# One in nine edge groups of a graph layer reads its table rows with matmuls of a compared source list

### What does this kernel compute?

```python
h = jnp.maximum(_layernorm(x), 0.0)                       # 3125 x 128, float32
def _mlp(x, W1, b1, W2, b2):
    return gelu(x @ W1 + b1) @ W2 + b2
messages = _mlp(h[src] + edge_attr, We1, be1, We2, be2)   # 53125 x 128
aggregated = segment_sum(messages, dst, num_segments=3125)
out = x + _mlp((1.0 + eps) * h + aggregated, Wu1, bu1, Wu2, bu2)
```

### What does the change do?

Groups 8, 17, ... 98 (11 of the 104) are "picked": they have no indirect DMAs. After the table rows are computed, they are kept in SBUF as three bf16 parts (`high3`, `mid3`, `lowest3`, made by ScalarE and GpSimd, ahead of the first gather in GpSimd's program). For a picked group the source indices of its 512 edges are loaded to all partitions, VectorE compares them with each of the 25 blocks' node numbers (one 128x512 operation for each block), and PE multiplies each comparison with the three parts: 25 blocks x 4 tiles x 3 parts = 300 products of 128 columns for a picked group, 3300 in all, spread over the PE program between the groups before it. They accumulate in a PSUM bank of their own, `mix` adds to the same bank, and ScalarE takes the gelu from there without a VectorE addition. `ZS` goes from 4 to 3 and `mix` is issued 2 groups ahead, not 3.

```diff
         self.W = max(hi - lo for lo, hi in self.window)
+        self.PERIOD = 9
+        self.picked = list(range(self.PERIOD - 1, self.FG - self.FTG, self.PERIOD))
         self.node_group = [max(g for g in range(self.FG) if self.window[g][0] < e) for e in self.node_end]
...
         return min(self.FTG, self.FT - g * self.FTG)
+
+    def by_rows(self, g):
+        return g - sum(h < g for h in self.picked)
+
+    def of_ordinal(self, r):
+        return [g for g in range(self.FG) if g not in self.picked][r]
+
+    def selections(self, g):
+        out = []
+        for i, h in enumerate(self.picked):
+            first = self.picked[i - 1] + 1 if i else 0
+            if first <= g < h:
+                n = h - first
+                out += [(i, b) for b in range((g - first) * self.NB // n, (g - first + 1) * self.NB // n)]
+        return out
 
...
                 self.put("rows_add", o + 2, q)
+                self.put("split", o + 2, q)
         self.slots = 1 + max(slot for _, slot in self.at)
...
     HEAD = s.DT * s.NX
-    EA, RW, ZS, PR, MS, OH, AG = 5, 6, 4, 3, 5, 5, 2
-    AHEAD, OH_AHEAD = 3, 2
+    EA, RW, ZS, PR, MS, OH, AG = 5, 6, 3, 3, 5, 5, 2
+    AHEAD, OH_AHEAD = 2, 2
+    SELECT = 12
+    CENTRE = NP * NB // 2
     TAKE, MIX, SUM, UP, ACTIVE, DOWN, ADD, STORE = 1, 2, 3, 3, 3, 4, 5, 9
...
             "p (b d) -> p b d", d=D)
+        spare = parts[:, 0:3, :, :].rearrange("p a b d -> p (a b d)")
+        select = spare[:, 0:SELECT * T * P].rearrange("p (a n) -> p a n", n=T * P)
+        src_rows = spare[:, SELECT * T * P:(SELECT + 4) * T * P].bitcast(I32).rearrange("p (a n) -> p a n", n=T * P)
+        offset = spare[:, (SELECT + 4) * T * P:(SELECT + 6) * T * P].bitcast(F16).rearrange("p (a n) -> p a n", n=T * P)
+        place_i, place = sb("place_i", [P, 1], I32), sb("place", [P, 1])
         stats = sb("stats", [P, NB, 6])
...
         rows_out = [sem(f"rows_out{i}") for i in range(2)]
+        high3, rest3, mid3, lowest3 = sem("high3"), sem("rest3"), sem("mid3"), sem("lowest3")
+        placed, offset_ready, select_ready, selected = (sem("placed"), sem("offset_ready"), sem("select_ready"),
+                                                        sem("selected"))
+        src_in = [sem(f"src_in{i}") for i in range(2)]
         ea_in = [sem(f"ea_in{i}") for i in range(EA)]
...
         def z_ps(g, j):
-            o = (g % ZS) * BANK + j * D
+            o = (ZS if g in s.picked else s.by_rows(g) % ZS) * BANK + j * D
             return ps[:, o:o + D]
...
         def z_group(g):
-            o = (g % ZS) * BANK
+            o = (ZS if g in s.picked else s.by_rows(g) % ZS) * BANK
             return ps[:, o:o + s.tiles(g) * D]
...
         def agg_ps(c, lo, hi):
-            o = (ZS + c % AG) * BANK - s.cols(c)[0]
+            o = (ZS + 1 + c % AG) * BANK - s.cols(c)[0]
             return ps[:, o + lo:o + hi]
...
         def node_ps(c, i):
-            o = i * BANK if c == NC - 1 else (ZS + AG + i) * BANK
+            o = i * BANK if c == NC - 1 else (ZS + 1 + AG + i) * BANK
             return ps[:, o:o + width(c)]
+
+        def grow_rows(c):
+            return grows[0:NP, c % 2, 0:len(s.blocks(c)) * D]
+
+        def rest3_rows(c):
+            return rest[0:NP, c % 2, 0:len(s.blocks(c)) * D]
+
+        def src_columns(i):
+            g = s.picked[i]
+            return t["src_row"][g * T * P:(g + 1) * T * P].partition_broadcast(P)
 
...
                              ).then_inc(rows_out[c % 2], 16)
+            for i in range(2):
+                sp.dma_start(src_rows[:, i, :], src_columns(i)).then_inc(src_in[i], 16)
             sp.dma_start(dst_tile[:, :], t["dst_tiles"]).then_inc(dst_tile_in, 16)
...
                     sp.dma_start(ea[:, g % EA, 0:s.tiles(g) * P], edge_columns(g)).then_inc(ea_in[g % EA], 16)
+                if g in s.picked and s.picked.index(g) + 2 < len(s.picked):
+                    i = s.picked.index(g) + 2
+                    sp.wait_ge(offset_ready, i - 1)
+                    sp.dma_start(src_rows[:, i % 2, :], src_columns(i)).then_inc(src_in[i % 2], 16)
                 for c in node_due(g, STORE):
...
             pool.memset(unit[:, :], 1.0)
+            pool.iota(place_i[:, :], pattern=[[0, 1]], base=CENTRE, channel_multiplier=1).then_inc(placed, 1)
+            pool.wait_ge(placed, 1)
+            pool.tensor_copy(place[:, :], place_i[:, :]).then_inc(placed, 1)
             pool.memset(col["epsln"][:, :], EPS_LN).then_inc(eye, 1)
...
 
+            for c in range(NC):
+                part3 = [part(1, i, c) for i in range(3)]
+                pool.wait_ge(high3, c + 1)
+                pool.tensor_tensor(rest3_rows(c), grow_rows(c), part3[0], ALU.subtract).then_inc(rest3, 1)
+                pool.wait_ge(rest3, c + 1)
+                pool.tensor_copy(part3[1], rest3_rows(c)).then_inc(mid3, 1)
+                pool.wait_ge(mid3, c + 1)
+                pool.tensor_tensor(part3[2], rest3_rows(c), part3[1], ALU.subtract).then_inc(lowest3, 1)
             pool.wait_ge(rows_out[0], 16 * ((NC + 1) // 2))
...
             for g in range(G):
+                if g in s.picked:
+                    continue
+                r = s.by_rows(g)
                 for j in range(s.tiles(g)):
-                    if j == 0 and g >= RW:
-                        pool.wait_ge(pre_ready, g - RW + 1)
+                    if j == 0 and r >= RW:
+                        pool.wait_ge(pre_ready, r - RW + 1)
                     pool.indirect_dma_start(
-                        out=rows[:, g % RW, j * D:(j + 1) * D], out_offset=None, in_=table,
+                        out=rows[:, r % RW, j * D:(j + 1) * D], out_offset=None, in_=table,
                         in_offset=bass.IndirectOffsetOnAxis(ap=table_idx[:, g * T + j:g * T + j + 1], axis=0),
-                    ).then_inc(gathered[g % RW], 16)
+                    ).then_inc(gathered[r % RW], 16)
 
...
                     dve.wait_ge(rows_out[c % 2], 16 * (c // 2))
+                    dve.wait_ge(rest3, c - 1)
                 for i, b in enumerate(s.blocks(c)):
...
                 ins.then_inc(oh_ready, 1)
+
+            def source_offsets(i):
+                if i == 0:
+                    dve.wait_ge(placed, 2)
+                dve.wait_ge(src_in[i % 2], 16 * (i // 2 + 1))
+                if i >= 2:
+                    dve.wait_ge(select_ready, NB * (i - 1))
+                dve.tensor_scalar(offset[:, i % 2, :], src_rows[:, i % 2, :], place[:, 0:1], None, ALU.subtract
+                                  ).then_inc(offset_ready, 1)
+
+            def select_sources(i, b):
+                u = i * NB + b
+                if b == 0:
+                    source_offsets(i)
+                    dve.wait_ge(offset_ready, i + 1)
+                if u >= SELECT:
+                    dve.wait_ge(selected, u - SELECT + 1)
+                dve.tensor_scalar(select[:, u % SELECT, :], offset[:, i % 2, :], float(b * NP - CENTRE), None,
+                                  ALU.is_equal).then_inc(select_ready, 1)
 
...
                 window_onehots(g)
+            for i, b in s.selections(0):
+                select_sources(i, b)
             check_input()
...
                         window_onehots(g + OH_AHEAD)
-                    dve.wait_ge(z_ready, g + 1)
-                    dve.wait_ge(gathered[g % RW], 16 * (T * (g // RW) + s.tiles(g)))
-                    if g >= PR:
-                        dve.wait_ge(msg_ready, g - PR + 1)
-                    w = s.tiles(g) * D
-                    dve.tensor_tensor(pre[:, g % PR, 0:w], z_group(g), rows[:, g % RW, 0:w],
-                                      ALU.add).then_inc(pre_ready, 1)
+                    if g not in s.picked:
+                        r, w = s.by_rows(g), s.tiles(g) * D
+                        dve.wait_ge(z_ready, g + 1)
+                        dve.wait_ge(gathered[r % RW], 16 * (T * (r // RW) + s.tiles(g)))
+                        if r >= PR:
+                            dve.wait_ge(msg_ready, s.of_ordinal(r - PR) + 1)
+                        dve.tensor_tensor(pre[:, r % PR, 0:w], z_group(g), rows[:, r % RW, 0:w],
+                                          ALU.add).then_inc(pre_ready, 1)
+                    for i, b in s.selections(g + 1):
+                        select_sources(i, b)
             dve.wait_ge(flagged, 11)
...
                     keep_turned(c)
+                for c in plan.due("split", slot):
+                    act.wait_ge(rows_kept, c + 1)
+                    act.copy(part(1, 0, c), grow_rows(c)).then_inc(high3, 1)
 
...
                 if g < G:
-                    act.wait_ge(pre_ready, g + 1)
+                    w = s.tiles(g) * D
+                    if g in s.picked:
+                        act.wait_ge(z_ready, g + 1)
+                        act.wait_ge(selected, NB * (s.picked.index(g) + 1))
+                        summands = z_group(g)
+                    else:
+                        act.wait_ge(pre_ready, s.by_rows(g) + 1)
```

(34 more changed lines are left out.)

### Where does the old version spend its time?

How to read it: one execution, slowest core, us unless ns; L and a number is a source line. 1 busy time by engine, 2 the same in 40 slices (tenths; PEclk the granted TensorE clock), 3 DMA queues, 4 the chain that set the end, 5 groups by cost and what they waited for, 6 DMA issues and landing times.

```text
span 1158.7 us, 13340 instructions
## 1 busy us (share of the span) xinstructions
PE 792.9 (68%) x4388; PEld 542.0 (47%) x4388; DVE 410.7 (35%) x1590; ACT 241.1 (21%) x423; POOL 442.3 (38%) x481
## 2 busy tenths in 40 slices
PE   2589999999999999903556553455664445575536
PEld 1245555554445554603456443444654444465425
DVE  6999999810000111242322221122132202222212
ACT  2677767600000000100110110011011001101101
POOL 1240000010110000075766466666656666665650
PEclk9999999999999999956665765686575668657758
DMA  2200100100000000072332232233333323232420
GB/s 85 84 2 11 12 11 11 38 27 1 1 1 1 9 18 9 24 158 52 103 89 80 84 89 80 80 100 90 88 96 87 90 75 98 87 90 76 116 61 15
DMA packets 46283, 67.42 MB, mean 58 GB/s; under 512 B 15908, under 2 KB 25861, under 8 KB 45954
## 3 DMA queue, kind: packets, MB, share of 16 engines
q1 hardware_dynamic: 29763, 37.63, 11.6%
q0 software_dynamic: 13312, 27.29, 9.7%
q10 hardware_dynamic: 3135, 1.60, 0.5%
HBM read 63.18 MB, written 3.30 MB: 57 GB/s over the span
## 4 chain that ended last, share of the span: by engine, by line
PE 54%; issue 22%; DVE 13%; another core or an unknown queue 6%; DMA 3%; ACT 1%; SPq 0%; ACTq 0%; DVEq 0%
PE f_ps L953 22%; PE f_ps L1035 13%; PE f_ps L984 11%; DVE f_region L529 3%; DVE f_region L531 2%; DVE f_region L527 2%; DVE f_region L533 2%; PE f_ps L927 1%; PE f_ps L928 1%; PE f_ps L864 1%; DMA inv<-f_rstd 1%; PE f_ps L857 1%; DMA f_adj<-in_dst_next 1%; DMA f_rcntT<-in_dst_pt 1%
## 5 line engine op out<-in xcount | busy, mean ns | idle before, releaser
L474 POOL DMA_INDIRECT f_adj<-table,f_table_idx x416 | 394.0, 947 | 362.7 <-DMA table<-f_region 127.0
L953 PE MATMUL f_ps<-f_adj,f_parts 125*128 125x500 fp8e4 (+1 forms) x1575 | 331.2, 352 | 0.0
L1035 PE MATMUL f_ps<-f_adj 128*128 128x94 f32 (+20 forms) x984 | 184.2, 326 | 155.5 <-issue 131.0
L984 PE MATMUL f_ps<-f_We,f_region 128*128 128x128 f32 x832 | 170.6, 336 | 130.3 <-issue 128.9
L1035 PEld LDWEIGHTS f_ps<-f_adj 128*128 128x128 f32 x984 | 172.5, 250 | 177.9 <-issue 171.9
L641 DVE TENSOR_SCALAR f_adj<-f_iota,f_dst_abs 128x94 f32<-128x94 f16 (+4 forms) x416 | 85.3, 277 | 403.0 <-remote 346.8
L984 PEld LDWEIGHTS f_ps<-f_We,f_region 128*128 128x128 f32 x832 | 143.2, 241 | 140.5 <-issue 140.4
L953 PEld LDWEIGHTS f_ps<-f_adj,f_parts 125*128 125x128 bf16 x1575 | 143.4, 97 | 130.0 <-issue 10.9
L844 ACT ACTIVATE f_adj<-f_adj 128x512 f32<-128x512 f32 x104 | 64.3, 628 | 425.1 <-DVE f_adj L738 322.0
L759 ACT CAST f_adj<-f_ps 128x500 f32 x213 | 125.9, 591 | 48.8 <-PE f_ps L864 36.3
L463 POOL CAST f_parts<-f_rest 125x512 bf16<-125x512 f32 (+1 forms) x21 | 12.6, 598 | 266.9 <-DVE f_rest L553 266.4
(11 more groups left out here) (118 smaller groups left out, 365.0 us busy)
## 6 DMA issues: line engine op xcount, KB each, us to landing
f_region<-in_edge_attr_T SPq DMA_DIRECT2D x104, 256.0 KB
f_adj<-table,f_table_idx POOLq DMA_INDIRECT x416
f_xT<-in_xT SPq DMA_DIRECT2D x1, 1562.5 KB, 6.8
f_adj<-inv SPq DMA_DIRECT2D x1, 1562.5 KB
table<-f_region SPq DMA_DIRECT2D x6, 250.0 KB
out<-f_xT SPq DMA_DIRECT2D x6, 250.0 KB
f_rcntT<-inv SPq DMA_DIRECT2D x5, 250.0 KB, 3.7
f_parts<-in_x ACTq DMA_DIRECT2D x1, 812.5 KB
```

The lines of the kernel that those rows point to most:

```text
L474: pool.indirect_dma_start(out=rows[:, g % RW, j * D:(j + 1) * D], out_offset=None, in_=table, in_offset=bass.IndirectOffsetOnAxis(ap=table ...
L953: ins = pe.matmul(ps[:, dense_ps(i):dense_ps(i) + width(c)], parts[0:NP, (l % 2) * 3 + p, b, :], adj[0:NP, b, lo:hi].bitcast(F8), start=b ...
L984: ins = pe.matmul(z_ps(g, j), ea[:, g % EA, j * P:(j + 1) * P], weights["We1"][:, :], start=True, stop=True)
L1035: ins = pe.matmul(agg_ps(c, lo, hi), msg[:, g % MS, j * D:(j + 1) * D], onehot[:, g % OH, j, at_lo:at_lo + hi - lo], start=opens and j == ...
```

### What were the times without the change?

| | |
|---|---|
| median of 3 runs (lowest to highest) | 1159.15 us (1158.67 to 1171.0) |
| the profiled execution: its own time, its span | 1160.6 us, 1158.7 us |
| PE busy over the span | 792.9 us (68%) |
| VectorE, ScalarE, GpSimd busy | 410.7, 241.1, 442.3 us |
| first, last indirect DMA starts | 493.74 us, 1122.56 us |
| granted TensorE clock in windows of 40 to 58 us between 560 and 1158 us | 0.51 to 0.79 |

### What was predicted before the run?

The edge stage sets the end, with no engine full; PE's 655 us would stand against 630 us from first to last gather. Adding 25 us for that excess and 30 us for slow stretches to 1159 gave 1214 us, range 1115 to 1310.

### Faster or slower?

Slower: a run takes 4.4% more time than it did.

| | before | with the change |
|---|---|---|
| median | 1166.78 us (10 runs, 1153.61 to 1175.27) | 1212.60 us (10 runs, 1209.18 to 1218.81) |
| ratio | | 1.0439, 95% interval 1.0399 to 1.0479 |
| profiled execution: own time, span | 1160.6, 1158.7 us | 1213.08, 1211.3 us |
| gathers; start of the first and of the last | 416; 493.7 and 1122.6 us | 372; 493.0 and 1168.0 us |

A forecast was written before the change was run, and what follows sets the result against it.

The forecast's parts named there:

- The gathers: GpSimd's stream in the edge stage: the change takes out 44 gathers of 1.25 us each, 55 us.
- VectorE: Edge stage: 275 added comparisons of some 0.45 us each, 125 us, mostly going into VectorE's idle time.
- PE's work: Edge stage: 355 us for PE's own two groups plus 300 us for products, 655 us against 630 us.
- The price of a product at full clock: PE, edge stage: 60 ns for each of 3300 products, 198 us at full clock.
- the old mean of 0.67: PE's clock in the edge stage, at which the 3300 products were put at about 300 us.
- PE's slow stretches: Edge stage: 30 us added to the forecast for slow stretches of PE that remain.
- Each product that meets such a stretch: PE, edge stage: each new product that meets a slow stretch costs 0.7 us or more.
- The slow stretches: PE, edge stage: 10 to 20 us at one instruction each 0.7 us, ending some 3 us after gathers pause.
- strongest case for a faster kernel: Edge stage: busy PE returns to 2.4 GHz, needs about 235 + 198 us; 1100 us. Faster by over 1%: 0.30.

### Why was the prediction right, and where its sum was not?

**The cause.** The 3300 added products make the kernel slower. With all of the change in place but only 275 of them (one for each block of a picked group, not twelve), it took 1096.96 us, with all of them 1212.60 us: 116 us for 3025 products, or some 128 us by the ratios to the kernel before of the same series (0.9339 and 1.0439). They stand in PE's program between the sums and edge products that let VectorE free the ring of gathered rows, so GpSimd waits 218.2 us on the ring where it waits 101.7 us with few products. No run moved the products to another place in PE's program, so what their order costs isn't told apart from what their sheer time on PE costs. What the change brings is less: 51 us for the 44 gathers (1148.39 us with every gather back and no product, against 1096.96 us), and 18 to 28 us from the lead of two groups, the three PSUM banks and the splitting of the table together (1148.39 us against 1166.78 and 1175.95 us of the kernel before in the two series). So 18 to 28 us and 51 us are gained and 116 to 128 us lost. In the chain of work that ended last PE now has 67% of the span, 19% with the new products alone, where it had 54%.

**The gathers.** The prediction put 1.25 us on each, 55 us in all. Measured: 51 us, with the cost of comparisons and 275 products in it. Right.

**VectorE.** The prediction called the comparisons harmless at 0.45 us each. They take 0.293 us, and with all 275 in place the kernel still gained all but 4 us of the gathers' 55 us, no more than the runs of one kernel differ. Right.

**The forecast time** of 1214 us met 1212.60 us, but by luck: two terms of its sum were mis-sized and cancelled, and the gain of the shorter lead was left out.
- PE's work was set at 655 us: 355 for its two old groups and 300 for the products. Measured busy: 290 and 261, 551 us, 104 us less. The price of a product at full clock was right (60 ns, measured 61), but the prediction held the clock at the old mean of 0.67; with PE busier the stage's clock rose from 0.66 to 0.81 of 2.4 GHz. The Trainium skill, "TensorE: Matmul & The Clock Gate", "What's actually happening", says that the throttled state is the default and that activity releases it; this trace agrees, and so does the kernel before with a quarter of the gathers, which is at 1.00 with PE busy for 204 of 220 us.
- PE's slow stretches, in which it issues about one instruction each 0.7 us while the gathers run, were set at 30 us on top. In the changed kernel PE's three groups idle 83 + 34 + 29 = 146 us at issue. That is less than the 260 us of before, but far more than 30. PE's busy time (525 us, overlaps counted once) and this idle time are 671 us of a stage of 718.
- Each product that meets such a stretch was put at 0.7 us or more. Measured, 0.7 us is the slow end: from 896.5 to 907.7 us of the changed kernel PE issued 23 products, at first 3 to 5 each 1.4 us and at last one each 0.7 us, 0.5 us each in the mean.

**The slow stretches.** The prediction said that they last 10 to 20 us and end some 3 us after the gathers pause; in the trace they last 7 to 26 us. That the gathers cause them is shown: with a quarter of the gathers and PE's program untouched, the idle time at issue of the edge products fell from 128.9 to 0.9 us, and the kernel took 780.84 us, where it took 1175.95 us with all of them on the same chip. Rows of the kernel before around the end of one (start us, us, then as in the groups):

```profile
814.17 0.37 PE L984 MATMUL f_ps<-f_We,f_region 128*128 128x128 f32 x1 [1.72 <-issue]
...
815.57 0.29 PEld L984 LDWEIGHTS f_ps<-f_We,f_region 128*128 128x128 f32 x1 [2.51 <-issue]
...
816.27 0.37 PE L984 MATMUL f_ps<-f_We,f_region 128*128 128x128 f32 x1 [1.73 <-issue]
...
817.67 0.29 PEld L984 LDWEIGHTS f_ps<-f_We,f_region 128*128 128x128 f32 x1 [1.81 <-issue]
818.07 0.94 POOL L474 DMA_INDIRECT f_adj<-table,f_table_idx  x1 [0.30 <-issue]
819.07 0.37 PE L984 MATMUL f_ps<-f_We,f_region 128*128 128x128 f32 x1 [2.42 <-issue]
...
821.17 0.37 PE L984 MATMUL f_ps<-f_We,f_region 128*128 128x128 f32 x1 [1.73 <-issue]
821.87 1.07 PE L984 MATMUL f_ps<-f_We,f_region 128*128 128x128 f32 x2 [0.33 <-issue]
...
823.65 1.86 PE L1035 MATMUL f_ps<-f_adj 128*128 128x94 f32 x8
825.30 1.97 PE L984 MATMUL f_ps<-f_We,f_region 128*128 128x128 f32 x8
```

A matmul (PE) and its weight load (PEld) are two records; together they come at steps of 0.7 us (814.17, 815.57, 816.27, 817.67) or twice that. The last gather of this unbroken row of gathers is issued at 818.07; from 821.9 us on PE speeds up, and soon does eight matmuls in 1.9 us, where it did one in two or three.

**The prediction's strongest case for a faster kernel** was that a busier PE comes to full clock and the stage then follows the shorter stream of gathers, 1100 us. The clock came up only to 0.81 while all 372 gathers ran. With a quarter of the gathers it is 0.99 between 520 and 900 us, and PE then does the products at 61 ns; but even there they cost 171 us (951.84 us, against 780.84 us of the kernel before with the same cut, one run each), three times the 55 us that they can save.

**Left out** was the shorter lead, which the prediction didn't count. With the edge products issued two groups ahead, not three, and nothing else changed, the kernel before took 0.9886 (0.9813 to 0.9958) of its time; with three PSUM banks in place of four as well, 0.9830 (0.9749 to 0.9911).

### What carries over to other kernels?

Compare the price of both ways for one group before looking at which engine idles: here 4 gathers, 5 us of GpSimd, against 300 products, 18 us of PE at full clock. PE was only half busy by the page, but its idle time was not free room: it came from the gathers, and the products issued in it were slowed like the rest. An engine that got less to do, as GpSimd here, gains nothing where what frees its ring comes later: its wait for the ring grew by 105 us, its own work fell by 59. A forecast that meets the time can still rest on terms that cancel, so check each term.

### What did the runs show of the hardware?

While indirect DMAs run on without a pause, PE's instruction stream slows in stretches to about one record each 0.7 us (f32). In the changed kernel the bf16 products pass at 3 to 5 each 1.4 us at first, later at one each 0.7 us. In the kernel before most stretches start 8 to 16 us after the gathers resume and end 4 to 5 us after the last one is issued; in the changed kernel they start 5 to 8 us after and end 2 to 4 us after. VectorE and ScalarE take their usual time: at 808 us, within a stretch of the kernel before, an addition took 0.68 us and a gelu 0.63 us, at 790 us, outside, 0.69 and 0.63. One stretch of the changed kernel (start us, us):

```profile
809.83 1.01 PE L1093 MATMUL f_ps<-f_parts 125*128 125x128 bf16 x10
...
811.86 0.44 PE L1093 MATMUL f_ps<-f_parts 125*128 125x128 bf16 x5 [1.02 <-issue]
...
812.25 0.94 POOL L533 DMA_INDIRECT f_adj<-table,f_table_idx  x1 [0.30 <-issue]
...
813.32 0.33 PE L1093 MATMUL f_ps<-f_parts 125*128 125x128 bf16 x3 [1.02 <-issue]
...
814.73 1.38 PE L1093 MATMUL f_ps<-f_parts 125*128 125x128 bf16 x17 [0.50 <-issue]
```

In the kernel before, 294 of the 416 gathers cost 1176 - 781 = some 395 us, their own time and the slow stretches together, by far the largest cost of the edge stage. What PE's instruction stream and the gathers share was not settled: the trace shows their times, not the thing that they contend for.
